# A two-layer feature-crossing kernel: leftover products of layer one once per group, and four split pairs of layer two instead of three

### What does this kernel compute?

```python
def _cin_layer(h, h0, W, b):
    Hn, Mn = h.shape[1], h0.shape[1]
    Wr = W.reshape(W.shape[0], Hn, Mn)
    x = jnp.einsum('bhd,bmd,ohm->bod', h, h0, Wr) + b[None, :, None]
    return jax.nn.relu(x)
h0 = inputs                                   # [1024, 32, 64]
x1 = _cin_layer(h0, h0, W1, b1)               # 128 outputs from 32 x 32 products
direct2 = _cin_layer(x1[:, :64], h0, W2, b2)  # 128 outputs from 64 x 32 products
z = jnp.sum(jnp.concatenate([x1[:, 64:], direct2], axis=1), axis=-1)
h = jnp.concatenate([z, dense_ctx], axis=1)
h = jnp.maximum(h @ W_top1 + b_top1, 0.0)
h = jnp.maximum(h @ W_top2 + b_top2, 0.0)
y = h @ W_top3
```

### What does the change do?

The leftover products of layer one are computed once per group: partitions 0 to 31 hold those of chunk 0 and 32 to 63 those of chunk 1, and the two weights of a product, W1 at (i, i + 16) and at (i + 16, i), are added once at the start. The weights of the other chunk's rows are zero. TensorE still runs its leftover step for each chunk. In layer two pairs 1, 3, 5 and 7 are split instead of 2, 4 and 6, TensorE takes the pairs in another order, and since pair 7 has no product behind it, its `low` stands at the end of the phase.

```diff
-SPLIT = (2, 4, 6)
-PE_ORDER = (0, 1, 3, 2, 5, 4, 7, 6)
+SPLIT = (1, 3, 5, 7)
+PE_ORDER = (0, 2, 1, 4, 3, 6, 5, 7)
...
-        fields = sb("fields", [P, 2, N])
+        fields = sb("fields", [P, N])
+
+        apart = sb("apart", [64, 2, N])
...
+            def load_apart(i):
+
+                for k in range(2):
+                    for u in range(2):
+                        sp.dma_start(apart[32 * k:32 * k + 32, u, :],
+                                     window(i, k, APART * u, count=APART, step=0, reps=2)).then_inc(apart_here, 16)
...
                 if k == 0:
                     sp.wait_ge(stored, 16 * STORES * (i + 1))
+                    sp.wait_ge(z5_ready, i + 1)
+                    load_apart(i + 1)
...
-            def products16(i, k):
+            def products16(i):
+
+                dve.wait_ge(apart_here, 64 * (i + 1))
+                if exists(i, 0, 2):
+                    dve.wait_ge(z5_split, i)
+                dve.tensor_tensor(z5[:], apart[:, 0, :], apart[:, 1, :], op=ALU.mult).then_inc(z5_ready, 1)
...
             def phase(i, k):
-                products16(i, k + 1)
+                if k == 1:
+                    products16(i + 1)
                 products1(i, k + 1, 0)
                 products2(i, k, 0)
                 products2(i, k, 1)
                 products1(i, k + 1, 1)
-                low16(i, k + 1)
+                if k == 1:
+                    low16(i + 1)
                 for p in range(2, PAIRS2):
                     products2(i, k, p)
+                if PAIRS2 - 1 in SPLIT:
+                    low(i, k, NS - 1)
...
@@ scalar
             def phase(i, k):
-                high16(i, k + 1)
+                if k == 1:
+                    high16(i + 1)
...
                 high(i, k, 2)
+                high(i, k, 3)
...
@@ tensor
             def apart16(i, k):
 
-                pe.wait_ge(z5_split, 2 * i + k + 1)
+                pe.wait_ge(z5_split, i + k // 2 + 1)
                 for half in range(2):
-                    last = pe.matmul(ps1[k % 2][:, half, :], w5_parts[:], z5_parts[:, half * HALF:(half + 1) * HALF],
+                    last = pe.matmul(ps1[k % 2][:, half, :], w5_parts[:, k % 2, :], z5_parts[:, half * HALF:(half + 1) * HALF],
                                      start=False, stop=True)
```

More of the change, by code:

```diff
@@ L97, in build @@
         w5_minus_sb = sb("w5_minus_sb", [P, 1])
-        w5_parts = sb("w5_parts", [P, O], F32R)
+        w5_parts = sb("w5_parts", [P, 2, O], F32R)
         w2_sb = sb("w2_sb", [P, 2 * len(FULL), O])
@@ L118, in build @@
         w1b_sb = staged[:, 0:4 * O].rearrange("p (t o) -> p t o", o=O)
-        w5_sb = z2[:, 1, 1, 0:O]
-        w5_high = z2_high[:, 0, 0, 0:O]
+        w5_sb = z2[:, 1, 1, 0:4 * O].rearrange("p (t s o) -> p t s o", t=2, s=2)
+        w5_high = z2_high[:, 0, 0, 0:2 * O].rearrange("p (s o) -> p s o", o=O)
         y_sb = z1[0:1, 0, 0, :]
@@ L129, in build @@
         w1_here, w2_here, top_here = sem("w1_here"), sem("w2_here"), sem("top_here")
-        w1_ready, w5h_ready, w5_ready = sem("w1_ready"), sem("w5h_ready"), sem("w5_ready")
+        w1_ready, w5s_ready, w5h_ready, w5_ready = (sem("w1_ready"), sem("w5s_ready"), sem("w5h_ready"),
+                                                    sem("w5_ready"))
         w2h_ready, w2_ready = sem("w2h_ready"), sem("w2_ready")
@@ L135, in build @@
         stored0, stored = sem("stored0"), sem("stored")
-        fields_here = sem("fields_here")
+        fields_here, apart_here = sem("fields_here"), sem("apart_here")
         rot_here = [[sem(f"rot_here{s}_{j}") for j in range(2)] for s in range(2)]
@@ L149, in build, with window @@
         block = ctx.enter_context(nc.Block())
-        def window(i, k, first, count=F0, step=N):
+        def window(i, k, first, count=F0, step=N, reps=REPS):
             return bass.AP(tensor=scratch.tensor, offset=(2 * i + k) * (KEPT * N) + first * N,
-                           ap=[[N, count], [step, REPS], [1, N]])
+                           ap=[[N, count], [step, reps], [1, N]])
         def store(queue, g, qp, again, done):
@@ L186, in _, with load_fields @@
                 sp.dma_start(dst[:], src).then_inc(top_here, 16)
-            def load_fields(i, k, dst=fields):
-                sp.dma_start(dst[:, 0, :], window(i, k, 0, step=0)).then_inc(fields_here, 16)
-                sp.dma_start(dst[0:64, 1, :], window(i, k, APART, count=APART, step=0)).then_inc(fields_here, 16)
+            def load_fields(i, k, dst=fields[:]):
+                sp.dma_start(dst, window(i, k, 0, step=0)).then_inc(fields_here, 16)
+            def load_apart(i):
[3 more added lines that the diff above has]
+                                     window(i, k, APART * u, count=APART, step=0, reps=2)).then_inc(apart_here, 16)
             def load_rot(i, k, t):
@@ L216, in _ @@
                 load_rot(0, 0, t)
-            sp.wait_ge(fields_here, 32)
-            load_fields(0, 1, dst=x1_arr[:, 1, 0:2, :])
+            load_apart(0)
+            sp.wait_ge(fields_here, 16)
+            load_fields(0, 1, dst=x1_arr[:, 1, 0, :])
             for t in range(4):
@@ L226, in phase @@
                     sp.wait_ge(stored, 16 * STORES * (i + 1))
+                    sp.wait_ge(z5_ready, i + 1)
+                    load_apart(i + 1)
                 sp.wait_ge(z1_ready, PAIRS1 * (2 * i + k + 2))
-                sp.wait_ge(z5_ready, 2 * i + k + 2)
                 load_fields(i, k + 2)
@@ L285, in _ @@
             dve.tensor_tensor(w1_sb[:], w1_sb[:], w1b_sb, op=ALU.add).then_inc(w1_ready, 1)
-            dve.tensor_copy(w5_high, w5_sb).then_inc(w5h_ready, 1)
+            dve.tensor_tensor(w5_sb[:, 0, :, :], w5_sb[:, 0, :, :], w5_sb[:, 1, :, :], op=ALU.add).then_inc(w5s_ready, 1)
+            dve.wait_ge(w5s_ready, 1)
+            dve.tensor_copy(w5_high, w5_sb[:, 0, :, :]).then_inc(w5h_ready, 1)
             dve.wait_ge(w5h_ready, 1)
-            dve.scalar_tensor_tensor(w5_parts[:], w5_high.bitcast(F32), w5_minus_sb[:], w5_sb, op0=ALU.mult,
-                                     op1=ALU.add).then_inc(w5_ready, 1)
+            dve.scalar_tensor_tensor(w5_parts[:], w5_high.bitcast(F32), w5_minus_sb[:], w5_sb[:, 0, :, :],
+                                     op0=ALU.mult, op1=ALU.add).then_inc(w5_ready, 1)
             dve.wait_ge(w2_here, 16)
@@ L304, in source @@
             def source(i, k):
-                return x1_arr[:, 1, :, :] if isinstance(i, int) and 2 * i + k == 1 else fields
-            def products16(i, k):
[L310 to L314, removed]
+                return x1_arr[:, 1, 0:1, :] if isinstance(i, int) and 2 * i + k == 1 else fields[:].unsqueeze(1)
+            def products16(i):
[3 more added lines that the diff above has]
+                dve.tensor_tensor(z5[:], apart[:, 0, :], apart[:, 1, :], op=ALU.mult).then_inc(z5_ready, 1)
             def products1(i, k, j):
                 src = source(i, k)
+                dve.wait_ge(fields_here, 16 * (2 * i + k + 1))
                 dve.wait_ge(rot_here[k % 2][j], 32 * (i + k // 2 + 1))
@@ L321, in products1, with low16 @@
                     dve.wait_ge(mm1_done, 3 * (2 * i + k - 1) + j + 1)
-                dve.tensor_tensor(z1[:, j, :, :], src[:, 0:1, :].to_broadcast([P, 2, N]),
+                dve.tensor_tensor(z1[:, j, :, :], src.to_broadcast([P, 2, N]),
                                   rot[:, k % 2, 2 * j:2 * j + 2, :], op=ALU.mult).then_inc(z1_ready, 1)
-            def low16(i, k):
-                dve.wait_ge(z5h_ready, 2 * i + k + 1)
+            def low16(i):
+                dve.wait_ge(z5h_ready, i + 1)
                 dve.tensor_tensor(z5_parts[64:128, :], z5[:], z5_parts[0:64, :].bitcast(F32),
@@ L361, in phase @@
                 products1(i, k + 1, 1)
-                low16(i, k + 1)
+                if k == 1:
+                    low16(i + 1)
                 for p in range(2, PAIRS2):
                     products2(i, k, p)
-            products16(0, 0)
+                if PAIRS2 - 1 in SPLIT:
+                    low(i, k, NS - 1)
             products1(0, 0, 0)
+            products16(0)
             products1(0, 0, 1)
-            low16(0, 0)
+            low16(0)
             phase(0, 0)
@@ L377, in _ @@
                 products2(LOOPS, 1, p)
+            if PAIRS2 - 1 in SPLIT:
+                low(LOOPS, 1, NS - 1)
         @block.scalar
@@ L382, in _, with high16 @@
             act.wait_ge(w1_here, 96)
[L384 to L388, removed]
+            def high16(i):
+                act.wait_ge(z5_ready, i + 1)
+                if exists(i, 0, 2):
+                    act.wait_ge(mm1_done, 3 * (2 * i))
                 act.activation(z5_parts[0:64, :], z5[:], ACT.Copy).then_inc(z5h_ready, 1)
@@ L446, in phase @@
                 high(i, k, 2)
-            high16(0, 0)
+                high(i, k, 3)
+            high16(0)
             relu1(0, 0)
@@ L615, in layouts @@
     i = np.arange(APART)
```

(7 more changed lines are left out.)

### What did one profiled run look like?

How to read it: one execution, slowest core, us unless ns; L and a number is a source line. 1 busy time by engine, 2 the same in 40 slices (tenths; PEclk the granted TensorE clock), 3 DMA queues, 4 the chain that set the end, 5 groups by cost and what they waited for, 6 DMA issues and landing times.

```text
span 2190.0 us, 23317 instructions
## 1 busy us (share of the span) xinstructions
PE 2152.5 (98%) x6108; PEld 1156.5 (53%) x6108; DVE 1998.5 (91%) x974; ACT 1169.3 (53%) x4623; POOL 609.7 (28%) x418
## 2 busy tenths in 40 slices
PE   4999999999999999999999999999999999999998
PEld 1555555555555555555555555555555555555553
DVE  3999999999999999999999999999999999999982
ACT  1555555555655645645645645645645645645643
POOL 5565655655655655655000000000000000000000
PEclk9999999999999999999999999999999999999999
DMA  7766767766766767766656656656656656656630
GB/s 227 179 166 168 178 168 169 177 169 169 176 169 170 175 170 170 174 171 170 156 151 148 154 152 148 154 152 148 152 152 151 152 153 150 152 151 152 151 70 0
DMA packets 105725, 342.98 MB, mean 157 GB/s; under 512 B 19457, under 2 KB 19841, under 8 KB 105586
## 3 DMA queue, kind: packets, MB, share of 16 engines
q1 hardware_dynamic: 92562, 322.24, 59.6%
q0 software_dynamic: 13152, 20.60, 3.7%
HBM read 195.97 MB, written 12.59 MB: 95 GB/s over the span
## 4 chain that ended last, share of the span: by engine, by line
PE 96%; DMA 1%; ACT 1%; DVE 1%; POOL 0%; SPq 0%; issue 0%; ACTq 0%
PE ps L523 50%; PE ps L515 24%; PE ps L489 20%; PE ps L498 1%; PE ps L580 1%; DVE z L350 1%; ACT ps L404 0%; DMA x_arr<-x 0%; POOL gathered L264 0%; DMA rot<-field_rows 0%; DVE z_low L336 0%; PE ps L585 0%; PE ps L574 0%; PE ps L575 0%; DMA gathered<-in_table,row_no 0%
## 5 line engine op out<-in xcount | busy, mean ns | idle before, releaser
L350 DVE TENSOR_TENSOR z<-x_arr,rot 128x2048 f32<-128x2048 f32 x512 | 1154.3, 2286 | 115.2 <-PE ps L523 103.9
L523 PE MATMUL ps<-z,w_sb 128*128 128x512 f32 x2560 | 1143.4, 594 | 7.3 <-DVE z L350 7.2
L404 ACT ACTIVATE ps<-ps,b_sb 128x64 f32<-128x64 f32 x2048 | 597.9, 319 | 347.1 <-PE ps L515 347.0
L523 PEld LDWEIGHTS ps<-z,w_sb 128*128 128x128 f32 x2560 | 487.2, 190 | 547.4 <-issue 521.1
L404 ACT ACTIVATION_READ_ACCUMULATOR ps<-ps,b_sb 128x1 f32 x2048 | 492.2, 240 | 0.0
L264 POOL DMA_INDIRECT gathered<-in_table,row_no x256 | 449.8, 1757 | 104.1 <-issue 102.9
L436 ACT ACTIVATE z_high<-z 128x2048 fp32r<-128x2048 f32 x192 | 367.2, 1913 | 192.9 <-DVE z L350 192.7
L489 PE MATMUL ps<-z,w_sb 128*128 128x512 f32 x1024 | 460.4, 593 | 3.9 <-DVE z L322 3.9
L336 DVE TENSOR_TENSOR z_low<-z,z_high 128x2048 fp32r<-128x2048 f32 x192 | 438.9, 2286 | 6.3 <-ACT z_high L436 6.3
L515 PE MATMUL ps<-z_high,w_high 128*128 128x512 f32 x768 | 318.5, 495 | 0.0
L489 PEld LDWEIGHTS ps<-z,w_sb 128*128 128x128 f32 x1024 | 194.6, 190 | 224.7 <-issue 213.7
(11 more groups left out here) (32 smaller groups left out, 293.7 us busy)
## 6 DMA issues: line engine op xcount, KB each, us to landing
rot<-field_rows SPq DMA_DIRECT2D x256, 512.0 KB, 5.9
x_arr<-x SPq DMA_DIRECT2D x128, 512.0 KB, 7.7
x_arr<-x SPq DMA_DIRECT2D x256, 256.0 KB, 6.0
fields<-field_rows SPq DMA_DIRECT2D x63, 512.0 KB, 3.9
fields<-field_rows SPq DMA_DIRECT2D x63, 256.0 KB, 4.3
field_rows<-gathered POOLq DMA_DIRECT2D x62, 128.0 KB, 4.7
gathered<-in_table,row_no POOLq DMA_INDIRECT x256, 5.6
field_rows<-gathered POOLq DMA_DIRECT2D x62, 64.0 KB, 5.1
```

Of the source, the lines that this page charges most:

```text
L350: dve.tensor_tensor(z2[:, p % 4, :, :], x1_arr[:, k, 2 * ARR[p]:2 * ARR[p] + 2, :], rot[:, k, TILE[p]:TILE[p] + 1, :].to_broadcast([P, 2, N]),
L404: last = act.activation(ps[rows, half, at:at + D], ps[rows, half, at:at + D], ACT.Relu, bias=bias[rows, :], accum_out=sums[rows, e:e + 1])
L523: last = pe.matmul(ps[:, half, :], w2_sb[:, 2 * FULL.index(p) + a, :], z2[:, p % 4, a, half * HALF:(half + 1) * HALF], start=(begin and a ...
```

### How fast was the old version?

| | before |
|---|---|
| median of 3 runs | 2192.73 us (2191.51 to 2193.34) |
| profiled execution | 2191.64 us, span 2190.0 us |
| TensorE matmul (PE) busy | 2152.5 us, 98% |
| VectorE (DVE) busy | 1998.5 us, 91% |
| ScalarE (ACT) busy | 1169.3 us, 53% |
| GpSimd (POOL) busy | 609.7 us, 28% |
| chain of waits that ended last | PE 96%, DMA, ACT and DVE 1% each |
| mean granted TensorE clock | 0.998 |

### What was expected?

VectorE was to become the bound at about 34.9 us a chunk against TensorE's 32.6, 1.6 us over before; 63 of them, about 100 us, less some 3 us at the end, gave 2290 us, range 2255 to 2312.

### Did it help?

New time over old: 1.0673, so slower.

| | before | after |
|---|---|---|
| median of 4 runs | 2192.12 us | 2339.83 us (2337.75 to 2340.74) |
| ratio | | 1.0673, 95% interval 1.0654 to 1.0691 |
| span of the profiled execution | 2190.0 us | 2338.3 us |
| TensorE matmul busy | 2152.5 us | 2174.9 us |
| VectorE busy | 1998.5 us | 2071.2 us |

The kernel became 147.7 us slower. The forecast was 2290 us with a range to 2312 us: the direction held, the size did not.

A forecast was written before the change was run, and what follows sets the result against it.

The forecast's parts named there:

- TensorE gains some 0.65 us a chunk: Layer two: splitting a fourth pair, 2.74 us against 3.42 us plain, brings TensorE's chunk to about 32.6 us.
- VectorE then becomes the bound: Chunk loop: 31.5 + 2.2 - 1.2 = 32.5 us of VectorE work, with waits about 34.9 us against TensorE's 32.6.
- the last subtraction waits: End of each chunk: pair 7's subtraction directly behind its product leaves VectorE idle 2.1 to 2.2 us for ScalarE's copy.
- half a microsecond is lost ahead of the third subtraction: Layer one's sums need 5.3 us of ScalarE between two copies, where the new order leaves about 4.6 us.
- the sum of these terms: VectorE per chunk: 32.5 + 2.2 + 0.5, less a little overlap, about 34.9 us, 1.6 us over before.
- A stretch of 133 us: Chunk loop before: TensorE busy throughout, 62 VectorE operations at 15 a chunk, so about 33.25 us a chunk.
- a little overlap: VectorE's chunk: deduction from 32.5 + 2.2 + 0.5 that gives about 34.9 us.
- 3 us were counted as saved at the end: End of the kernel: TensorE has less left to do, some 3 us off the rise of about 100 us.
- The way to the other side: VectorE's wait taken up elsewhere, TensorE still bounds: 0.65 us less in 64 chunks, 2151 us; faster given 0.05.

### Why the kernel became slower, and why by more than forecast

The change takes the leftover products of layer one once per group of two chunks and splits four pairs of layer two into high and low halves instead of three. It made the kernel 147.7 us slower (2192.1 to 2339.8 us). The cause is the place of one operation. VectorE's subtraction for the last pair, 7, stands directly behind VectorE's own product 7, and needs ScalarE's copy of that product. The copy takes 1.91 us, and VectorE stands idle for 2.06 us in every chunk; with it 0.4 to 0.6 us ahead of the third subtraction. With product 7 put ahead of the third subtraction and nothing else changed, the kernel took 2164.2 us, 175.6 us less than the changed kernel and 28 us less than the kernel before.

The 50 us beyond the forecast are some 22 us from a kernel before that was taken too slow per chunk, some 14 us by which the new chunk was taken too short, 9 to 10 us at the start and the end, and for the rest rounding.

Point by point, on the forecast of 2290 us (2255 to 2312):

- The forecast said that TensorE gains some 0.65 us a chunk from the fourth split pair. Right: with the waits taken away TensorE sets the pace, and a chunk takes 32.29 us instead of 32.91.
- It said that VectorE then becomes the bound with 32.5 us of work. Right in direction, the work a little too large: 368.53 us busy in 400 us, at 35.12 us a chunk, is 32.4 us, and with the reordered product, where fewer waits break it up, 398.20 us in 400 us at 32.29 us is 32.1 us. This work alone would cost nothing, as VectorE there does all of it inside TensorE's 32.29 us.
- It said that the last subtraction waits 2.1 to 2.2 us for ScalarE's copy in every chunk. Right, and the main cause: 2.06 us, seen 60 times at just that length. With the copy of pair 7 half as large the wait was 1.21 us and the kernel 61 us faster, while the waits for copies had fallen by 59 us. On the copy's own length, the Trainium skill's page "ScalarE: Activation LUTs", section "What ACT_TABLE_LOAD costs", gives 186 ns plus 0.833 ns per column for an activation with constant scale and bias, by which 2048 columns take an estimated 1.89 us; the traces agree with 1.91 us.
- It said that half a microsecond is lost ahead of the third subtraction, where the sums of layer one keep ScalarE. Right: 0.42 to 0.57 us.
- The step that failed is the sum of these terms into a rise per chunk: 1.6 us forecast, 2.21 us measured, which is some 40 us in all. First, the kernel before was taken 0.34 us a chunk too slow. A stretch of 133 us with 62 VectorE operations was taken as four chunks, 33.25 us each, although 62 at 15 a chunk is 4.1 chunks; the distance between two like operations is 32.91 us. Second, a term was left at nothing: in 17 groups of two chunks TensorE's clock fell after its pause ahead of pair 7. Such a group took 70.7 us, the others 69.58 us. This is 1.1 us for each of the 17, some 19 us in all or 0.3 us a chunk, and brings the chunk from 34.79 to 35.12 us on average. The forecast of 34.9 us lay near the 34.79 us in part by luck. The stretch of 133 us had made VectorE's work 0.3 us too large as well, and the 0.3 us that was taken off the work and waits of 35.2 us as "a little overlap" made up for it. Busy time of an engine already has the overlap of neighbouring operations taken out: two products of 2.29 us each show as 4.49 us.
- The start was left out. The four loads of the leftover fields stand behind the rotated fields, the first leftover product runs at 35.33 us instead of 26.30, and the first product of layer two 6.5 us later. The merged leftover products alone, with three split pairs, gave 2199.6 us, 7.3 us over the kernel before, with the chunk unchanged at 32.91 us. On the other hand 3 us were counted as saved at the end; from the first product of layer two to the closing layers the time grew by 141.6 us, just what 64 chunks account for, so nothing was saved there. These two are the rest, 9 to 10 us.
- The way to the other side was given as VectorE's wait being taken up elsewhere, at 2151 us. It did not come about in this kernel, but it is what the reordered one shows: 2164.2 us, of which some 6 are the later start (55.86 us instead of 49.76).

What the evidence does not settle: why TensorE's clock fell after 17 of its 31 pauses of 2.6 to 2.8 us and not after the other 14. The 19 us that these falls cost are read from the lengths of the groups in one trace; no kernel was run in which they alone were taken away.

### What carries over to other kernels?

Where one engine makes a value, a second one converts it and the first one needs the result back, put at least one independent operation of the first engine between the two: here one exchanged pair of operations was worth 175.6 us of 2340. Price such a hand-over by the second engine's full duration plus 0.15 us (here 2.06 us of idle time for a copy of 1.91 us, and 1.21 us for one of 1.06 us), for every place in the order where nothing follows the product. Take the period of a loop from the distance of two like operations, and check a wait against the ring of engines that it lies on: in the kernel before, a new wait of 2.06 us cost 1.13 us a chunk, though the engines' own sums left room for all but 0.3.

### What did the runs show of the hardware that was not expected?

TensorE's clock fell after some pauses of 2.6 to 2.8 us, and not after others of the same length. In the kernel after, TensorE stood idle for 2.77 us ahead of pair 7 and then ran its matmuls at half the rate; the timeline, in which L536 is a split pair, with two later stretches at the full rate:

```profile
1316.72 0.88 PE L536 MATMUL ps<-z_high,w_high 128*128 128x512 f32 x2 [2.77 <-DVE z_low L349]
1317.39 1.05 PE L536 MATMUL ps<-z_high,w_low 128*128 128x512 f32 x2
1318.24 1.06 PE L536 MATMUL ps<-z_low,w_high 128*128 128x512 f32 x2
...
1334.97 1.03 PE L536 MATMUL ps<-z_high,w_high 128*128 128x512 f32 x2
1335.85 0.63 PE L536 MATMUL ps<-z_high,w_low 128*128 128x512 f32 x2
1336.31 0.64 PE L536 MATMUL ps<-z_low,w_high 128*128 128x512 f32 x2
...
1458.13 0.73 PE L536 MATMUL ps<-z_high,w_high 128*128 128x512 f32 x2 [2.77 <-DVE z_low L349]
1458.70 0.63 PE L536 MATMUL ps<-z_high,w_low 128*128 128x512 f32 x2
1459.17 0.63 PE L536 MATMUL ps<-z_low,w_high 128*128 128x512 f32 x2
```

and the 4 us from the start of each of the two pairs behind a pause of 2.77 us, the granted clock (PEclk) being the third figure from the end:

```profile
1316.70:1320.70 4.00, 3.98 (x10) 3.12 (x11) 4.00 (x2) 0.00 (x0) 0.00 (x0) 0.57 0.29 77
1458.10:1462.10 4.00, 3.97 (x15) 2.94 (x16) 4.00 (x2) 0.87 (x6) 0.00 (x0) 1.00 0.54 114
```

Two matmuls start 0.85 us after the two before them at the lower level (1317.39 to 1318.24) and 0.46 to 0.47 us at the higher one (1335.85 to 1336.31). The granted clock of the first 4 us is 0.57, partly at 1.2 and partly at 2.4 GHz, and of the other 1.00. The Trainium skill's page "TensorE: Matmul & The Clock Gate", section "What's actually happening", names the same two levels. Pair 7 took 4.45 us with the lower clock (1316.72 to 1321.17) and 2.90 us without (1458.13 to 1461.03).

Over the whole execution TensorE stood idle for 2.6 to 2.8 us ahead of pair 7 31 times, in one chunk of each group of two. After 17 of these pauses the pair took 4.1 to 4.5 us, after the other 14 it took 2.9 us; after the pauses of 0.60 to 1.05 us in the other chunks no slowing shows. In the last two chunks pauses of 2.05 and 2.19 us were followed by slow matmuls too. The slower pair is passed on. ScalarE's sums of layer two wait for it, its copy of pair 1 stands behind them, and VectorE waits for this copy ahead of the first subtraction, 0.78 us here:

```profile
1321.37 0.29 ACT L423 ACTIVATE ps<-ps,b_sb 128x64 f32<-128x64 f32 x1 [7.03 <-PE ps L536]
...
1326.51 1.91 ACT L455 ACTIVATE z_high<-z 128x2048 fp32r<-128x2048 f32 x1
...
1328.45 2.29 DVE L349 TENSOR_TENSOR z_low<-z,z_high 128x2048 fp32r<-128x2048 f32 x1 [0.78 <-ACT z_high L455]
```

There are 17 such waits, 0.45 to 0.79 us long and 12 us in all, each 11.4 to 11.8 us behind the start of one of the 17 slow pairs. The groups with a slow pair are the ones that took 70.7 us instead of 69.58.
